# Half of one tap of a deformable convolution: four gathers replaced by matrix products with row and column hats

## The chip, the cores and the metric

The program runs on all 8 cores of one Trainium2 chip, the same code on each core, one image of the batch per core. The metric is the device time of the slowest core in microseconds; the number quoted for a kernel is the median of several executions.

## The reference, cut to what matters

Four layers follow each other on an image of 128 channels and 32x32 pixels: an attention with two 3x3 convolutions, a position attention, a gated scan on a pooled image, and a deformable convolution block. The change lies in the last, whose core is below (h has 32 channels; tap k has its base shift ky, kx and, for each pixel, an offset and a mask that are computed from h).

```python
off = conv3x3(h, woff) + boff
o = off[:, :18].reshape(B, 9, 2, H, W); mask = sigmoid(off[:, 18:])
y = o[:, :, 0] + base_y;  x = o[:, :, 1] + base_x
samp = bilinear(h, y, x) * mask            # four neighbours, zero outside the image
out = einsum('bckhw,ock->bohw', samp, w2)  # 9 taps, 32 -> 32 channels
```

Then batch norm and relu, a 1x1 convolution back to 128 channels, batch norm, the residual, relu.

## The kernel before, in words

The five engines have one instruction list each, written out by hand, and wait for each other on semaphores; an engine executes its list strictly in order. There is no planner. Everything up to the deformable block (matrix products with float32 split into high and low parts, softmax, scan) is untouched but for the names of some semaphores.

The deformable block, in the order of the code:

- h stands in `S4` with a border of one pixel, four copies of the 32 channels shifted by (0 or 1) rows and columns, so that a column of `S4` holds the four neighbours of a pixel. ACT (L920) and DVE (L1219) write it out of PSUM. PE transposes it in nine tiles (L736), ACT (L922, L926) and DVE (L1221) copy them to `quads`, and SP stores them to a table in HBM in three pieces (L277): one row of 128 numbers per pixel, its 2x2 neighbourhood times 32 channels.
- PE computes the offsets in two halves of 512 pixels (L743), ACT adds the bias (L924, L928, to `off4`), PE turns them to pixels on the partitions (`offset_columns`, L751), and DVE works out, for each half, the table row of each pixel and tap (L1229 to L1243, `ix`) and the four bilinear weights times the mask (L1246 to L1255, `wq`); the mask's sigmoid is on ACT (L931).
- POOL issues the gathers (L352 to L359): nine taps times eight tiles of 128 pixels, 72 indirect DMAs, each of which fetches 128 table rows of 512 bytes into its own place in `G`. The list `parts` (L217) groups them: two parts of four tiles a tap, and for the last tap 4, 2, 1 and 1. Each part has a semaphore. POOL's last work before is the residual sum `res` (L349). The first gather waits for the first half's `ix` and for all three pieces of the table; the fifth waits for the second half's `ix`.
- DVE, for each part in order (L1258 to L1268): waits for the gathers, multiplies by the four weights (L1262), sums the four neighbours (L1265), and transposes in 32x32 blocks (L1268) into `flipped[k]`.
- PE multiplies `flipped[k]` by the tap's weights and accumulates nine taps in one bank (L770). Then ACT applies batch norm and relu (L935), PE the 1x1 convolution in four matmuls (L777), DVE and ACT add the residual and finish (L1273, L938), and SP and ACT store the two halves of the output.

The loop on POOL that the change shortens:

```python
for n, (k, a, b) in enumerate(parts):
    if k == 0: pool.wait_ge(S["ix"], a // HT + 1)
    if n == 0: pool.wait_ge(S["table_in"], 16 * 3)
    for t in range(a, b):
        pool.indirect_dma_start(G[:, k, t, :], None, table, IndirectOffsetOnAxis(
            ap=ix[:, TAPS * t + k:TAPS * t + k + 1], axis=0)).then_inc(gathered[n], 16)
```

Of the kernel before, what the change touches and what calls it, by code (L numbers as in the profile page):

```python
# [14 lines left out]
N = H * W  # L15
# [14 lines left out]
OFFS = 2 * TAPS + TAPS  # L30
h2, w2 = H // 2, W // 2
# [9 lines left out]
        ("c1b", 1), ("c2b", 1), ("gnw", 1), ("gnb", 1), ("bd", 1), ("bv", 1), ("boff", 1), ("own", 1),  # L41
        ("bn1", 4), ("bn2", 5), ("bn3", 4)]
# [14 lines left out]
def build(nc, x, first, rest, convs, masks, table, out):  # L57
    with ExitStack() as ctx:
# [130 lines left out]

        coden = wt[:, AT_REST["coT"][0]:AT_REST["coT"][0] + C + 1]  # L190
# [17 lines left out]
        for n in ("x_in x_in1 wa_in wb_in wt_in c1_in c2_in zeroed wh wl wv_ps vb_ps vb_sb xh xl xsum kvt_ps kvt_sb "  # L208
                  "fold vbn sq4 ksq krn kn q_ps qh ql qsq qss_ps nrow rvr_ps rrow kv_ps m2_sb u_ps rden at at_ps "
                  "c1h c1l c2h c2l   ah al c1_ps hh hl "  # L210
                  "c2_ps x1 x1h x1l consts bias_ps bnv bnr krt gn_rt tap_ps Ya Yv f_ps fh fl f1T_ps f1T_sb s_ps mx "
                  "nmh nml nmrow_ps nmrow nmlow st_ps e pv_ps U zt_ps rec zs zb_ps x2a x2 stats pooled stat pivot_ps pivot gn_ps dev gnv gn "
                  "y0 wy gate_ps gate y1 es y2 dv_ps dl scan_in scan yg z2_ps zp up rs res w1s w1c_ps w1c w1_ps s4a s4v "
                  "tab_ps quads_a quads_v table_in off4_ps off4 offT_ps w2d "
                  "ixs wt1 em wq ix corner gw sm flip conv_ps h3 w3_ps o ob stored").split():
            S[n] = ctx.enter_context(nc.semaphore("s_" + n))
        parts = [(k, a, b) for k in range(TAPS) for a, b in (((0, 4), (4, 8)) if k < TAPS - 1 else ((0, 4), (4, 6), (6, 7), (7, 8)))]  # L217
# [65 lines left out]
        def _(pool):  # L283
# [67 lines left out]

            for n, (k, a, b) in enumerate(parts):  # L352
                if k == 0:
                    pool.wait_ge(S["ix"], a // HT + 1)
                if n == 0:
                    pool.wait_ge(S["table_in"], 16 * 3)
                for t in range(a, b):
                    pool.indirect_dma_start(G[:, k, t, :], None, table, bass.IndirectOffsetOnAxis(  # L358
                        ap=ix[:, TAPS * t + k:TAPS * t + k + 1], axis=0)).then_inc(gathered[n], 16)  # L359

        @block.tensor
        def _(pe):
# [28 lines left out]
            mm(bank(7)[:, 0:C], vec("vb").to_broadcast([128, 128]), w("rwT"), start=True, stop=True).then_inc(S["vb_ps"], 1)  # L391
# [72 lines left out]
            def first_conv():  # L464

                banks, n = (4, 5), [0, 0]

                def taps_of(h, dys, i, j):
                    for dy in dys:
                        for dx in range(3):  # L470
                            tap = 3 * dy + dx
                            m = mm(bank(banks[h]), c1[:, i, tap * C:(tap + 1) * C],  # L472
                                   attn[:, j, dy + HR * h:dy + HR * h + HR, dx:dx + W], start=n[h] == 0, stop=n[h] == 26)
                            n[h] += 1
                    return m
# [12 lines left out]
                taps_of(0, (0, 1, 2), 1, 0).then_inc(S["c1_ps"], 1)  # L488
                taps_of(1, (0, 1, 2), 0, 0)
                taps_of(1, (0, 1, 2), 0, 1)  # L490
                taps_of(1, (0, 1, 2), 1, 0).then_inc(S["c1_ps"], 1)

            def conv(cw, banks, high, low, done):

                for h in range(2):
# [4 lines left out]
                    for p, (group, wparts, j) in enumerate(parts):  # L500
                        need = h + 1 if p < 2 and h == 0 else 2
                        pe.wait_ge(S[(high, low)[j]], need)
# [6 lines left out]
                    m.then_inc(S[done], 1)  # L509
# [10 lines left out]
            conv(c2, (6, 7), "hh", "hl", "c2_ps")  # L520
# [188 lines left out]
            mm(y1, aa, m9, start=False, stop=True).then_inc(S["y1"], 1)  # L709
            mm(bank(4)[:, 0:NP], w("winG"), y0, start=True, stop=True).then_inc(S["gate_ps"], 1)  # L710
# [36 lines left out]

            def offset_columns(h):
# [14 lines left out]
            offsets(1)  # L763
            offset_columns(1)


            pe.wait_ge(S["w2d"], 5)
            for k in range(TAPS):
                pe.wait_ge(S["flip"], 2 * k + 2 + 2 * (k == TAPS - 1))
# [10 lines left out]
        def _(act):  # L780
# [12 lines left out]
            act.wait_ge(S["vb_ps"], 1)  # L793
# [47 lines left out]
            for h in range(2):  # L841
                act.wait_ge(S["c1_ps"], 2)
                a_(attn[:, 0, inner_rows(h), 1:W + 1], image(bank(4 + h), W), ACT.Identity, bias=vec("c1b")).then_inc(S["hh"], 1)  # L843
# [59 lines left out]
            act.wait_ge(S["y1"], 1)  # L903
            a_(es, y1, ACT.Sigmoid, scale=gs[:, 11:12]).then_inc(S["es"], 1)
            act.wait_ge(S["gn"], 5)
            act.wait_ge(S["gate_ps"], 1)
            a_(gate, bank(4)[:, 0:NP], ACT.Sigmoid, scale=gs[:, 11:12], bias=gs[:, 10:11]).then_inc(S["gate"], 1)
            act.wait_ge(S["dv_ps"], 1)
            a_(dl, bank(6)[:, 0:NP], ACT.Sigmoid, bias=vec("bd")).then_inc(S["dl"], 1)
# [19 lines left out]
            for h in range(2):  # L929
                act.wait_ge(S["ixs"], 7 * h + 1)  # L930
                a_(em[:, HT * h:HT * h + HT, :], turned(h)[:, :, 18:27], ACT.Sigmoid).then_inc(S["em"], 1)  # L931

# [10 lines left out]
        def _(dve):  # L943
# [92 lines left out]
            for h in range(2):  # L1036
                dve.wait_ge(S["hh"], h + 1)
                v.scalar_tensor_tensor(attn[:, 1, inner_rows(h), 1:W + 1], image(bank(4 + h), W), vec("c1b"),
                                       attn[:, 0, inner_rows(h), 1:W + 1].bitcast(F32), ALU.add, ALU.subtract).then_inc(S["hl"], 1)
# [20 lines left out]
            for h in range(2):  # L1060
                dve.wait_ge(S["c2_ps"], h + 1)
# [117 lines left out]
            dve.wait_ge(S["es"], 1)  # L1179
# [3 lines left out]
            dve.wait_ge(S["dl"], 1)  # L1183
# [12 lines left out]
            dve.wait_ge(S["gate"], 1)  # L1196
# [27 lines left out]
            base = w("base").rearrange("p (t k) -> p t k", t=T)  # L1224
            for h in range(2):
# [18 lines left out]
                                ALU.add).then_inc(S["ix"], 1)  # L1244
                dve.wait_ge(S["wt1"], h + 1)
# [10 lines left out]


# [19 lines left out]
def _columns(i, np):  # L1277
# [75 lines left out]
    r["base"] = full(base)  # L1353
    r["own"] = (8.0 * np.arange(128))[:, None]
# [43 lines left out]
```

## Time and profile before

| what | us |
|---|---|
| median of 3 runs | 224.88 |
| lowest and highest of them | 223.28, 225.26 |
| the profiled execution, its own time | 222.77 |
| its span on the slowest core (core 6) | 220.4 |
| spans of all eight cores | 217.2 to 220.4 |

The profile is of one execution. A span reaches from the first to the last instruction of a core. Times inside it count from the span's start. PE is TensorE's matmul, PEld its weight load, DVE is VectorE, ACT ScalarE, POOL GpSimd, SP SyncE; a q behind an engine is its queue. L12 is line 12 of the kernel. An indirect DMA on POOL is busy while its descriptors are made, not until its data land. PEclk is the clock granted to TensorE as a share of 2.4 GHz. A row is of core 6 unless its group names another.

### The profile page before, as it was taken

Reading aid. Unit: us, or ns where it says so; the run is one execution under the profiler, and the core shown is the slowest. Engines: PE = TensorE matmul, PEld = TensorE weight load, DVE = VectorE, ACT = ScalarE, POOL = GpSimd, SP = SyncE. Lnnn points to the kernel's source line nnn. Section 1 sums busy time; section 2 is a strip of 40 time slices with the busy share of each in tenths; the row PEclk is TensorE's granted clock in tenths of the full one; section 3 lists DMA queues with packets and bytes.
Section 4 is the critical chain, followed back from the end, with each engine's and each line's share of the span. In section 5 each row is a group of like instructions: output and inputs, shape, how many; then the busy total and the mean of one; then the engine's idle time right before and its main releaser. Section 6 shows DMA issues by size and latency. Waiting matters only on the chain.

```text
span 217.2 us, 1804 instructions; the slowest of 8 cores (217.2 to 220.4 us)
## 1 busy us (share of the span) xinstructions
PE 121.3 (56%) x613; PEld 75.6 (35%) x613; DVE 104.2 (48%) x239; ACT 50.0 (23%) x102; POOL 93.2 (43%) x115
## 2 busy tenths in 40 slices
PE   6969999999999989999884002022020202012040
PEld 4739877777635634573442000000000000000010
DVE  0683460523687852755548143633333544433622
ACT  2393411113666477432141000000000000000013
POOL 9914500000001500210032877777777878787600
PEclk9999999999999999999998555555555555555555
DMA  5591000000000000000012221111121112111202
GB/s 143 138 312 46 0 2 0 3 0 0 0 2 0 3 0 0 0 3 0 0 36 74 54 57 57 54 51 58 48 60 48 60 48 60 48 60 48 54 6 97
DMA packets 4827, 9.40 MB, mean 43 GB/s; under 512 B 1353, under 2 KB 2642, under 8 KB 4690
## 3 DMA queue, kind: packets, MB, share of 16 engines
q0 software_dynamic: 2304, 4.72, 7.4%
q1 hardware_dynamic: 2082, 3.91, 5.8%
q10 hardware_dynamic: 432, 0.66, 1.1%
q8 instruction: 5, 0.08, 0.1%
q14 instruction: 4, 0.03, 0.0%
HBM read 8.17 MB, written 1.11 MB: 43 GB/s over the span
## 4 chain that ended last, share of the span: by engine, by line
PE 41%; POOL 30%; issue 11%; DVE 8%; DMA 5%; ACT 4%; POOLq 1%; SPq 0%; DVEq 0%; ACTq 0%
POOL G L358 30%; PE psum L506 6%; PE psum L472 6%; PE psum L532 4%; PE psum L543 2%; DMA wa<-in_first 2%; PE psum L584 2%; PE psum L576 2%; PE psum L693 2%; PE psum L555 2%; PE psum L612 2%; PE psum L633 2%; DMA quad_table<-work 1%; DVE kvt L961 1%; DMA G<-quad_table,ix 1%
## 5 line engine op out<-in xcount | busy, mean ns | idle before, releaser
L358 POOL DMA_INDIRECT G<-quad_table,ix x72 | 68.2, 947 | 26.0 <-issue 19.2
L770 PE MATMUL psum<-E,Y 128*128 128x256 f32 x16 | 9.7, 712 | 73.7 <-issue 73.7
L1262 DVE TENSOR_TENSOR G<-G,psum 128x512 f32<-128x512 f32 (+2 forms) x20 | 12.7, 634 | 49.6 <-DMA G<-quad_table,ix 49.2
L770 PEld LDWEIGHTS psum<-E,Y 128*128 128x128 f32 x16 | 4.0, 312 | 78.8 <-issue 78.8
L935 ACT ACTIVATE kvt<-psum,bnb,bns 128x256 f32<-128x256 f32 x1 | 0.6, 565 | 92.0 <-PE psum L770 92.0
L326 POOL TENSOR_TENSOR G<-G 9x256 f32<-9x256 f32 x1 | 0.6, 633 | 45.2 <-ACT G L872 45.2
L1265 DVE TENSOR_REDUCE kvt<-G 128x128 f32<-128x512 f32 (+2 forms) x20 | 18.6, 932 | 0.7
L506 PE MATMUL psum<-attn,c 128*128 128x512 f32 x54 | 13.4, 408 | 0.4 <-ACT attn L843 0.4
L472 PE MATMUL psum<-attn,c 128*128 128x512 f32 x54 | 13.6, 410 | 0.0
L506 PEld LDWEIGHTS psum<-attn,c 128*128 128x128 f32 x54 | 10.1, 189 | 3.4 <-issue 0.5
L472 PEld LDWEIGHTS psum<-attn,c 128*128 128x128 f32 x54 | 10.1, 190 | 2.7
L1089 DVE TENSOR_REDUCE mx<-psum 128x1 f32<-128x1024 f32 x8 | 9.3, 1219 | 1.3 <-PE psum L555 1.3
L349 POOL TENSOR_TENSOR res<-x 128x512 f32<-128x512 f32 x2 | 2.7, 1331 | 15.0 <-DVE x L1213 15.0
L532 PE MATMUL psum<-x1p,wf 128*96 128x512 f32 x36 | 9.1, 411 | 0.0
L612 PE MATMUL psum<-xs,identr 128*128 128x512 f32 x25 | 8.9, 434 | 0.0
L340 POOL TENSOR_TENSOR work<-x 128x128 f32<-128x128 f32 (+1 forms) x3 | 1.6, 544 | 15.7 <-DVE x L1127 12.9
L576 PE MATMUL psum<-f 96*128 96x512 f32 x16 | 7.0, 453 | 1.0 <-ACT f L878 0.8
L1077 DVE COPY Y<-psum 32x512 f32<-32x512 f32 (+3 forms) x9 | 5.9, 654 | 2.3 <-PE psum L532 2.0
L532 PEld LDWEIGHTS psum<-x1p,wf 128*96 128x96 f32 x36 | 5.9, 164 | 3.0
L315 POOL TENSOR_TENSOR c<-G,c 128x1152 fp32r<-128x1152 f32 x1 | 2.6, 2637 | 7.4 <-ACT c L829 7.4
L612 PEld LDWEIGHTS psum<-xs,identr 128*128 128x128 f32 x25 | 4.6, 188 | 3.3 <-issue 2.6
L382 PE MATMUL psum<-ones 128*128 128x256 f32 x12 | 5.1, 571 | 1.2 <-POOL ones L285 1.0
(250 smaller groups left out, 241.1 us busy)
## 6 DMA issues: line engine op xcount, KB each, us to landing
wt<-in_rest SPq DMA_DIRECT2D x1, 1307.5 KB, 9.8
G<-in_convs SPq DMA_DIRECT2D x2, 576.0 KB, 5.9
G<-quad_table,ix POOLq DMA_INDIRECT x72
xin<-in_x SPq DMA_DIRECT2D x2, 256.0 KB, 4.9
wa<-in_first ACTq DMA_DIRECT2D x1, 256.5 KB, 4.7
quad_table<-work SPq DMA_DIRECT2D x1, 256.0 KB, 3.0
out_x<-res SPq DMA_DIRECT2D x1, 256.0 KB
out_x<-res ACTq DMA_DIRECT2D x1, 256.0 KB
```

The lines of the kernel that those rows point to most:

```text
L358: pool.indirect_dma_start(G[:, k, t, :], None, table, bass.IndirectOffsetOnAxis(ap=ix[:, TAPS * t + k:TAPS * t + k + 1], axis=0)).then_inc ...
L382: mm(bank(3)[:, 0:256], ones[:], ones[:].unsqueeze(1).to_broadcast([128, 2, 128]), start=True, stop=True)
L472: m = mm(bank(banks[h]), c1[:, i, tap * C:(tap + 1) * C], attn[:, j, dy + HR * h:dy + HR * h + HR, dx:dx + W], start=n[h] == 0, stop=n[h] ...
L506: m = mm(bank(banks[h]), cw[:, i, tap * C:(tap + 1) * C], attn[:, j, dy + HR * h:dy + HR * h + HR, dx:dx + W], start=n == 0, stop=n == 26)
L532: m = mm(bank(3 * h + n)[0:96, :], wf[:, i, dx].rearrange("p y r -> p (y r)"), x1p[:, part, image_rows(h), c0:c0 + W], start=dx == 0 and p ...
L576: mm(softmax_bank(T * g + 1 + j), f3[:, 128 * j:128 * (j + 1)], half_of(f2, g), start=True, stop=True)\
L612: mm(bank(b), identr[:], half_of(xs[:, 0, :], 0), start=True, stop=True)
L770: mm(bank(2)[:, 0:T * CB], w2d[:, k, :], flipped[k], start=k == 0, stop=k == TAPS - 1).then_inc(S["conv_ps"], 1)
L1077: v.tensor_copy(Y[s, i, to, :], image(bank(3 * h + n)[s, :], W)[:, fr, :]).then_inc(S["Yv"], 1)
L1089: v.tensor_reduce(mx[:, t:t + 1], bank(b, 2), AX_X, ALU.max).then_inc(S["mx"], 1)
L1262: v.tensor_tensor(four, four, wq[:, a:b, k, :].unsqueeze(3).to_broadcast([128, b - a, 4, CB]), ALU.mult).then_inc(S["gw"], 1)
L1265: v.tensor_reduce(part.rearrange("p (t c) -> p t c", c=CB), four.rearrange("p t g c -> p t c g"), AX_X, ALU.add)\
```

## The change

`DENSE = ((4, 0),)` names tap 4, first half of the pixels (512 pixels, 16 rows). For it the bilinear sample is written as a product. Let p run over the 1024 pixels of h, in eight tiles of four image rows. The weight of source pixel p for output pixel q is hat(x(q) - column of p) times hat(y(q) - row of p) times the mask of q, with hat(d) = max(0, 1 - |d|); the sample is the image (32 channels by 1024 pixels) times that matrix. What is done:

- `parts` leaves out (4, 0, 4): 19 parts in place of 20, 68 gathers in place of 72.
- POOL, between `res` and the gathers, copies the middle of `S4` (32 partitions, 32x32) to `hplain`, after waits for both of ACT's and the one of DVE's writes of `S4`.
- PE: `picked` broadcasts one row of `off4` to 128 partitions, three times (x offset, y offset, mask; 128x128 by 128x512 in float32), into banks 5, 6 and 7, once the table's tiles have left them; the first stands between `offsets(1)` and `offset_columns(1)`, the other two behind the latter. Then eight transposes turn `hplain` (`image_turned`), and `sampled` does eight products of 128x128 by 128x512 in float32, each after DVE's product of its tile. The loop over the nine taps follows these in PE's list; tap 4 waits for `dense` as well.
- ACT, behind the mask of the first half: Abs and Relu of the column distances (128x512), the dense mask's Sigmoid (128x512), then for eight tiles Abs (with the tile's row as bias) and Relu (128x512 each, bias from a column of ones), and after the eight products four copies of 32x512 into `flipped[4]`.
- DVE: the column distances (128x512, PSUM plus a constant), behind the first half's `ix` and ahead of the second half's index work; the row offsets (128x512) behind the second half's `ix`; the weights `wq` of both halves behind that, where before each half had its weights right behind its `ix`; then a copy of the turned image out of PSUM (128x256, written four times over, 1024 columns), the product of column hat and mask, and eight products of row hat and column hat (128x512, both inputs in SBUF), each after its hat on ACT. Only then the loop over the parts.
- The constants `rest` grow by 56 columns (28.7 KB on the 1307.5 KB of L267). Ten semaphores are merged into others with the same order of waits (for instance `es`, `gate` and `dl` into `gates`), and as many new ones come.

The core of the diff:

```diff
+DENSE = ((4, 0),)
+        hatx = (x1f0[:, 0:HALF], G4[:, 0:HALF])
+        hatm = (x1f0[:, HALF:N], G4[:, HALF:N])
+        disty = (kvf[:, 1536:2048], Yff[:, 2304:2816])
+        haty = [work[:, 1536 + HALF * k:2048 + HALF * k] for k in range(4)] + [kvf[:, 1024:1536]]
+        himg = Yf[:, 0, :].rearrange("p (t a c) -> p t a c", t=T, a=4)
+        hplain = x3[0:CB].rearrange("p a b -> p (a b)")
         parts = [(k, a, b) for k in range(TAPS) for a, b in (...)
+                 if (k, a // HT) not in DENSE]
@@ POOL
+            pool.wait_ge(S["res"], 2)
+            pool.wait_ge(S["s4a"], 2)
+            pool.wait_ge(S["s4v"], 1)
+            g.tensor_copy(image(hplain, W), S4[0:CB, 1:H + 1, 1:W + 1]).then_inc(S["plain"], 1)
@@ PE
+            def picked(n, first, last):
+                k, h = DENSE[n]
+                for a in range(first, last):
...
+                    o = (2 * k + 1, 2 * k, 2 * TAPS + k)[a]
+                    mm(bank(5 + a), w("sum4")[:, o:o + 1].to_broadcast([128, 128]), half_of(off4, h), start=True, stop=True)\
+                        .then_inc(S["picks"], 1)
+            def image_turned():
+                pe.wait_ge(S["plain"], 1)
+                for t in range(T):
+                    m = nc.tensor.transpose(bank(3)[:, CB * t:CB * (t + 1)], hplain[:, 128 * t:128 * (t + 1)], w("ident")[0:CB, 0:CB])
+                m.then_inc(S["himg_ps"], 1)
+            def sampled(n):
+                pe.wait_ge(S["himg"], 1)
+                pe.wait_ge(S["em"], 2)
+                for t in range(T):
+                    pe.wait_ge(S["near"], 11 * n + 4 + t)
+                    mm(bank(n), himg[:, t].rearrange("p a c -> p (a c)"), haty[(T * n + t) % 5],
+                       start=t == 0, stop=t == T - 1).then_inc(S["dense_ps"], 1)
             offset_columns(0)
             offsets(1)
+            pe.wait_ge(S["quads_a"], 2)
+            pe.wait_ge(S["quads_v"], 1)
+            picked(0, 0, 1)
             offset_columns(1)
+            picked(0, 1, 3)
+            image_turned()
+            for n in range(len(DENSE)):
+                if n:
+                    picked(n, 0, 3)
+                sampled(n)
             for k in range(TAPS):
-                pe.wait_ge(S["flip"], 2 * k + 2 + 2 * (k == TAPS - 1))
+                pe.wait_ge(S["flip"], sum(part[0] <= k for part in parts))
+                pe.wait_ge(S["dense"], 4 * sum(item[0] <= k for item in DENSE))
@@ ACT
+            def column_hats(n):
+                act.wait_ge(S["near"], 11 * n + 1)
+                a_(hatx[n], hatx[n], ACT.Abs).then_inc(S["hat"], 1)
+                act.wait_ge(S["hat"], 19 * n + 1)
+                a_(hatx[n], hatx[n], ACT.Relu, scale=-1.0, bias=ones[:, 0:1]).then_inc(S["hat"], 1)
+            def dense_mask(n):
+                act.wait_ge(S["picks"], 3 * n + 3)
+                a_(hatm[n], bank(7), ACT.Sigmoid).then_inc(S["hat"], 1)
+            def row_distances(n, t):
+                u = T * n + t
+                act.wait_ge(S["near"], 11 * n + 2)
+                if u >= 5:
+                    act.wait_ge(S["dense_ps"], u - 4)
+                a_(haty[u % 5], disty[n], ACT.Abs, bias=w("down")[:, t:t + 1]).then_inc(S["hat"], 1)
+            def row_hats(n, t):
+                act.wait_ge(S["hat"], 19 * n + (4 if t == 0 else 3 + 2 * t))
+                a_(haty[(T * n + t) % 5], haty[(T * n + t) % 5], ACT.Relu, scale=-1.0, bias=ones[:, 0:1]).then_inc(S["hat"], 1)
+            masks_of(0)
+            column_hats(0)
+            masks_of(1)
+            dense_mask(0)
+            for n in range(len(DENSE)):
...
+                row_distances(n, 0)
+                for t in range(1, T):
+                    row_distances(n, t)
+                    row_hats(n, t - 1)
+                row_hats(n, T - 1)
+            for n, (k, h) in enumerate(DENSE):
+                act.wait_ge(S["dense_ps"], T * (n + 1))
+                for a in range(4):
+                    r = slice(32 * a, 32 * a + 32)
+                    a_(image(flipped[k][r, 128 * h:128 * h + 128], 32), image(bank(n)[r, :], 128)[:, :, r], ACT.Copy).then_inc(S["dense"], 1)
@@ DVE
+            def column_distances(n):
+                dve.wait_ge(S["picks"], 3 * n + 1)
+                v.tensor_tensor(image(hatx[n], W), image(bank(5), W),
+                                w("gx")[:, W * n:W * (n + 1)].unsqueeze(1).to_broadcast([128, HR, W]), ALU.add).then_inc(S["near"], 1)
+            def row_offsets(n):
+                dve.wait_ge(S["picks"], 3 * n + 2)
...
+            def hats(n):
+                dve.wait_ge(S["hat"], 19 * n + 3)
+                v.tensor_tensor(hatx[n], hatx[n], hatm[n], ALU.mult).then_inc(S["near"], 1)
+                dve.wait_ge(S["near"], 11 * n + 3)
+                for t in range(T):
+                    dve.wait_ge(S["hat"], 19 * n + (6 + 2 * t if t < T - 1 else 19))
+                    y = haty[(T * n + t) % 5]
+                    v.tensor_tensor(y, y, hatx[n], ALU.mult).then_inc(S["near"], 1)
                 v.tensor_scalar(ix[:, HT * 9 * h:HT * 9 * (h + 1)], ixf[:, ts].rearrange("p a b -> p (a b)"), vec("own"), None,
                                 ALU.add).then_inc(S["ix"], 1)
+                if h == 0:
+                    column_distances(0)
+            row_offsets(0)
+            for h in range(2):
+                ts = slice(HT * h, HT * h + HT)
                 dve.wait_ge(S["wt1"], h + 1)
...
+            dve.wait_ge(S["himg_ps"], 1)
+            v.tensor_copy(himg, bank(3)[:, 0:T * CB].rearrange("p (t c) -> p t c", t=T).unsqueeze(2).to_broadcast([128, T, 4, CB]))\
+                .then_inc(S["himg"], 1)
+            for n in range(len(DENSE)):
...
+                hats(n)
```

## Rows read from the trace of the kernel before

**Rows 1.** The chain that ended last, in order of time: start, us, what.

```profile
115.83 2.35 DMA quad_table<-work
...
118.22 0.79 issue
...
120.48 0.94 POOL G L358
121.43 0.30 issue
```

**Rows 2.** Line 358 alone: the gathers on POOL, nanoseconds; idle before them.

```profile
L358 POOL DMA_INDIRECT G<-quad_table,ix x72: 940/944/1168, 119.0 to 207.9; - x72
...
  issue: 21.6, 71
```

**Rows 3.** Timeline of the gather stage: start us, us, engine line, idle before.

```profile
124.23 0.94 POOL L358 DMA_INDIRECT G<-quad_table,ix  x1 [0.30 <-issue]
...
125.97 0.69 DVE L1262 TENSOR_TENSOR G<-G,psum 128x512 f32<-128x512 f32 x1 [4.17 <-DMA G<-quad_table,ix]
...
180.58 0.69 DVE L1262 TENSOR_TENSOR G<-G,psum 128x512 f32<-128x512 f32 x1 [2.83 <-DMA G<-quad_table,ix]
181.30 1.02 DVE L1265 TENSOR_REDUCE kvt<-G 128x128 f32<-128x512 f32 x1
...
182.35 0.31 DVE L1268 STREAM_TRANSPOSE E<-kvt 128x128 f32<-128x128 f32 x1
...
207.88 0.94 POOL L358 DMA_INDIRECT G<-quad_table,ix  x1 [0.30 <-issue]
```

**Rows 4.** Timeline ahead of the gathers, 111 to 121 us.

```profile
111.45 1.28 POOL L349 TENSOR_TENSOR res<-x 128x512 f32<-128x512 f32 x1 [0.36 <-DVE x L1213]
...
112.67 0.43 ACT L920 ACTIVATE S<-psum 128x306 f32<-128x306 f32 x1 [1.34 <-PE psum L633]
...
114.69 0.69 DVE L1221 COPY work<-psum 128x512 f32<-128x512 f32 x1 [1.94 <-PE psum L736]
...
117.51 0.24 DVE L1243 TENSOR_SCALAR ix<-ixf,wt 128x36 uint32<-128x36 f32 x1
...
117.75 1.07 PE L751 MATMUL psum<-wt,xin 128*128 128x27 f32 x8 [0.81 <-ACT xin L928]
...
120.39 0.31 DVE L1243 TENSOR_SCALAR ix<-ixf,wt 128x36 uint32<-128x36 f32 x1
```

**Rows 5.** Line 334 alone: POOL's copies to 32 partitions, ns min/median/max.

```profile
L334 POOL COPY Y<-wt x4: 413/418/425, 74.7 to 76.1; 32x288 f32<-32x288 f32 x4
```

**Rows 6.** Groups of instructions by line and form: busy us, mean ns.

```profile
L770 PE MATMUL psum<-E,Y 128*128 128x256 f32 x16 | 9.7, 711 | 75.3 <-issue 66.6 <-DVE E L1268 8.7
...
L948 DVE TENSOR_TENSOR x1p<-x,x1p 128x512 fp32r<-128x512 f32 x2 | 1.4, 692 | 1.5 <-ACT x1p L847 1.5
...
L847 ACT ACTIVATE x1p<-x 128x512 fp32r<-128x512 f32 x2 | 1.3, 646 | 13.2 <-DVE x L1062 13.2
```

**Rows 7.** Stages: busy us of each engine, PEclk, DMA share, GB/s.

```profile
112.00:119.00 7.00, 6.02 (x53) 3.32 (x45) 4.01 (x20) 2.76 (x6) 0.73 (x1) 1.00 0.27 84
119.00:130.00 11.00, 0.00 (x0) 0.00 (x0) 4.61 (x20) 0.20 (x1) 8.55 (x9) 0.55 0.21 46
```

**Rows 8.** Lines 1213 (DVE) and 310 (POOL) alone, ns min/median/max.

```profile
L1213 DVE SCALAR_TENSOR_TENSOR x<-work x4: 418/423/1497, 108.9 to 109.9; 128x256 f32<-128x256 f32 x4
...
L310 POOL TENSOR_TENSOR G<-G x2: 456/722/987, 9.6 to 10.8; 128x128 f32<-128x128 f32 x2
```

**Rows 9.** What the other engine did during the long ones of rows 8, timeline.

```profile
109.70 1.39 POOL L349 TENSOR_TENSOR res<-x 128x512 f32<-128x512 f32 x1 [14.69 <-DVE x L1213]
...
10.79 0.68 DVE L948 TENSOR_TENSOR xs<-xin,xs 128x512 fp32r<-128x512 f32 x1
```

**Rows 10.** Timeline of core 7: a gather that starts inside a DVE instruction.

```profile
119.38 0.25 DVE L1241 SCALAR_TENSOR_TENSOR ixf<-ixf,wt,vv 128x36 f32<-128x36 f32 x1
119.46 0.99 POOL L358 DMA_INDIRECT G<-quad_table,ix  x1 [0.27 <-issue]
```

More of the change, by code:

```diff
@@ L207, in build @@
         S = {}
-        for n in ("x_in x_in1 wa_in wb_in wt_in c1_in c2_in zeroed wh wl wv_ps vb_ps vb_sb xh xl xsum kvt_ps kvt_sb "
+        for n in ("x_in x_in1 wa_in wb_in wt_in c1_in c2_in zeroed wh wl wv_ps  vb_sb xh xl xsum kvt_ps kvt_sb "
                   "fold vbn sq4 ksq krn kn q_ps qh ql qsq qss_ps nrow rvr_ps rrow kv_ps m2_sb u_ps rden at at_ps "
-                  "c1h c1l c2h c2l   ah al c1_ps hh hl "
-                  "c2_ps x1 x1h x1l consts bias_ps bnv bnr krt gn_rt tap_ps Ya Yv f_ps fh fl f1T_ps f1T_sb s_ps mx "
+                  "c1h c1l c2h c2l   ah al c_ps   "
+                  " x1 x1h x1l consts bias_ps bnv bnr krt gn_rt tap_ps Ya Yv f_ps fh fl f1T_ps f1T_sb s_ps mx "
                   "nmh nml nmrow_ps nmrow nmlow st_ps e pv_ps U zt_ps rec zs zb_ps x2a x2 stats pooled stat pivot_ps pivot gn_ps dev gnv gn "
-                  "y0 wy gate_ps gate y1 es y2 dv_ps dl scan_in scan yg z2_ps zp up rs res w1s w1c_ps w1c w1_ps s4a s4v "
+                  "y0 wy   ygate_ps gates  y2 dv_ps  scan_in scan yg z2_ps zp up rs res w1s w1c_ps w1c w1_ps s4a s4v "
                   "tab_ps quads_a quads_v table_in off4_ps off4 offT_ps w2d "
-                  "ixs wt1 em wq ix corner gw sm flip conv_ps h3 w3_ps o ob stored").split():
+                  "ixs wt1 em wq ix corner gw sm flip conv_ps h3 w3_ps o ob stored picks near hat himg himg_ps dense_ps dense plain").split():
             S[n] = ctx.enter_context(nc.semaphore("s_" + n))
-        parts = [(k, a, b) for k in range(TAPS) for a, b in (((0, 4), (4, 8)) if k < TAPS - 1 else ((0, 4), (4, 6), (6, 7), (7, 8)))]
+        parts = [(k, a, b) for k in range(TAPS) for a, b in (((0, 4), (4, 8)) if k < TAPS - 1 else ((0, 4), (4, 6), (6, 7), (7, 8)))
+                 if (k, a // HT) not in DENSE]
         gathered = [ctx.enter_context(nc.semaphore(f"s_gathered{n}")) for n in range(len(parts))]
@@ L501, in conv @@
                         need = h + 1 if p < 2 and h == 0 else 2
-                        pe.wait_ge(S[(high, low)[j]], need)
+                        pe.wait_ge(S[("ah", "al")[j]], 2 + need)
                         for dy, dx in group:
@@ L508, in conv @@
                                 n += 1
-                    m.then_inc(S[done], 1)
+                    m.then_inc(S["c_ps"], 1)
             pe.wait_ge(S["zeroed"], 4)
@@ L841, in _ @@
             for h in range(2):
-                act.wait_ge(S["c1_ps"], 2)
-                a_(attn[:, 0, inner_rows(h), 1:W + 1], image(bank(4 + h), W), ACT.Identity, bias=vec("c1b")).then_inc(S["hh"], 1)
+                act.wait_ge(S["c_ps"], 2)
+                a_(attn[:, 0, inner_rows(h), 1:W + 1], image(bank(4 + h), W), ACT.Identity, bias=vec("c1b")).then_inc(S["ah"], 1)
             act.wait_ge(S["zeroed"], 7)
@@ L1224, in _ @@
             base = w("base").rearrange("p (t k) -> p t k", t=T)
+            def column_distances(n):
[4 more added lines that the diff above has]
+                dve.wait_ge(S["picks"], 3 * n + 2)
+                v.tensor_tensor(image(disty[n], W), image(bank(6), W),
+                                w("gy")[:, HR * n:HR * (n + 1)].unsqueeze(2).to_broadcast([128, HR, W]), ALU.add).then_inc(S["near"], 1)
+            def hats(n):
[6 more added lines that the diff above has]
+                    v.tensor_tensor(y, y, hatx[n], ALU.mult).then_inc(S["near"], 1)
             for h in range(2):
```

59 lines of the change are left out of this document (39 added, 20 removed).

## The prediction

> **What bounds the kernel now.** I read the chain of waits first, from its end backwards. From 118 us to the last part the chain is the gathers: a gather holds POOL 0.94 us, 0.30 us of "issue" follows, the next comes [rows 1]. The view of line 358 alone says that all 72 look like that: median 944 ns, and 21.6 us of idle in 71 gaps, 0.304 each, with nobody waited for [rows 2]. So one gather costs 0.944 + 0.304 = 1.248 us, and the stage runs from 119.0 to 207.9 us because of their number alone. The timeline shows the other side of it: DVE waits for gathered data 2.8 to 4.2 us before each part, and a part takes it 2.08 us (180.58 to 182.66: product 0.69, sum 1.02, transpose 0.31) of the 5.0 us in which four gathers go out [rows 3]. DVE, PE and ACT have slack all through this stage. What sets its start is the table: the last piece lands at 115.83 + 2.35 = 118.2 us, 0.8 us later POOL starts [rows 1], while the first half's indices are ready at 117.75 and the second half's at 120.70 [rows 4].
>
> **The change part by part.**
>
> *Removed.* Four gathers: 4 x 1.248 = 4.99 us, all of it on the chain. What was late next behind a gather is the next gather: 68 are left, 84.9 us, against 19 x 2.08 = 40 us of DVE. The end (last part split in three, tap product, ACT, 1x1, store) is behind the last gather as before and only moves with it. DVE also loses one part, which costs nothing and gains nothing.
>
> *Before the gathers, POOL's copy.* It waits for ACT's second write of `S4`, done at 112.67 + 0.43 = 113.10, which is behind `res` (111.45 + 1.28 = 112.73) [rows 4]. No copy of 1024 elements is shown; the nearest is 32x288 in 0.418 us [rows 5], in proportion 1.5 us, and POOL's sum takes 1.28 us for 512 elements with two inputs, 2.6 us for 1024. It ends at 114.6 to 115.7, and the gathers wait for the table until 118.2: cost 0, with 2.5 us of cover left at the worse price. Who is queued behind it are only the gathers.
>
> *Before the gathers, PE and DVE.* `picked` goes ahead of `offset_columns(1)` and the column distances go ahead of the second half's indices. PE's first pick follows the offsets of the second half. The eight tap products at half the clock have two records of 0.71 us each for 256 columns [rows 6]; so 512 columns cost at most 2.8 us there, and about half of it, 1.4, at the full clock that is granted until 119 [rows 7]. `offset_columns(1)` stood at 117.75 behind the pick's start at about 117.0, so it moves by 0.7 (at most 2.1), and DVE adds one 128x512 sum, 0.69 as line 1221's copy [rows 4]. Second half's `ix` ready: 120.7 + 0.7 + 0.7 = 122.1, at worst 123.5. The fifth gather, which waits for it, went out at 124.23 [rows 3]. Cost 0, cover 0.7 us at worst. The table's copies on ACT and DVE stand ahead of all new work on their lists, and SP's queue has nothing new.
>
> *Beside the gathers, ACT and DVE.* From about 122.8 ACT has 16 hats of 128x512, 0.65 us each by its copy of that form [rows 6]: 10.3 us, to 133.1, and DVE's last of eight products ends 0.7 later, at 133.8. DVE's own additions ahead of that (two sums 1.4, the image copy of 1024 columns about 1.4 by twice line 1221, mask product 0.7) are shorter. Before, DVE took the first part at 125.97; now parts 0, 1 and 2 (ready at about 126, 131 and 136) wait, and it works them off at 2.08 each: 137.9 for two, 140.0 for three, and the fourth is ready at about 141. DVE is back in step some 60 us before the end, so all of this costs 0. If each of three changes of table on ACT were to add 1.3 us, it would be in step two parts later.
>
> *Beside the gathers, PE.* 3 picks, 8 transposes, 8 products of 512 columns; at the lower clock 8 x 2.8 = 22 us, from 124 to 147 at worst. PE's tap loop queues behind them, tap 0's data come at 133, but tap 4's only near 160 and the loop's end at 207. Cost 0. The four copies on ACT follow at once; nobody else wants ACT there.
>
> *The shared way into SBUF.* This is the one place where the added work can reach the gathers. The trace shows that POOL and DVE hold each other up: line 1213, a DVE instruction with two inputs in SBUF, takes 0.42 us, but 1.50 us where POOL's sum of line 349 runs beside it; line 310 on POOL takes 0.46, but 0.99 beside DVE's subtraction with two SBUF inputs [rows 8, 9]. The change puts nine products with two SBUF inputs beside the gathers (0.69 each [rows 6]), where before line 1262 has one input in PSUM. For a gather the nearest row is core 7's second: it starts inside such an instruction of 0.25 us and takes 0.99 instead of 0.944 [rows 10]: plus 0.05. Bounds: 0 below (no gather in the list is shorter than 940 ns, so a gain is excluded), 9 x 0.69 = 6.2 us above, if every product keeps a gather out for its whole length. By the nearest row 9 x 0.05 = 0.45, and as the products run about half of the time (0.69 of every 1.3 us) I take 0.3.
> The Trainium skill (SBUF — State Buffer, section "Who interferes with whom") speaks against the change here: a DVE instruction with two SBUF inputs and a GpSimd instruction that reads SBUF take the shared pair for the whole instruction, and the second is blocked until the first is done. The trace agrees for rows 8; for gathers it is the second rival below, where 4.99 shrinks to 1.5.
>
> *Sum.* -4.99 + 0.3 = -4.7 us. Against the profiled execution, 220.4 of span and 2.4 around it: 222.77 - 4.7 = 218.1. That execution lies 2.1 us under the median of the runs; the mean of all four times is 224.05, and the forecast is for a median of such runs: 224.05 - 4.7 = 219.4 us. With the median itself it would be 220.2.
>
> **The rivals.**
>
> *The start slips.* POOL's copy reads SBUF from 113.1 to 114.6 or 115.7, and line 1221, which writes the middle of the table, starts at 114.69 in that time. If it is held like line 1213 until the copy's end, the table and all gathers come 1.0 us later: -3.7, 220.4 us. Against it: line 1221 reads PSUM and has no second input, unlike the instructions of rows 8.
>
> *Gathers and products take turns.* If a gather as a whole and a product as a whole exclude each other, a gather and its product need 0.944 + 0.692 = 1.64 us in place of 1.248, for nine products 9 x 0.39 = 3.5 us: -1.5, 222.6 us, no measurable change (1% is about what a measurement of this kernel can tell from none). For it: line 1213 waited nearly a whole POOL sum. Against it: core 7's gather and line 1241 overlapped for 0.17 us and the gather grew by 0.05.
>
> *DVE keeps POOL out, slower than before.* Each of the nine products and the image copy holds a gather for its full length, and the gather's own 0.944 comes after it: 9 x 0.69 + 1.4 = 7.6 us in the stretch from 124 to 134, which is 2.6 more than the four gathers give: 226.7 us. The place is POOL's list at the hats, and it decides from 0.5 us of hold per instruction on. For it: line 310 was held 0.53 by an instruction of 0.68. Against it: the same row of core 7.
>
> *The change doesn't do what it says* (the dense tap late, so that PE waits at tap 4) would need `dense` after 160 us; it is due at 135 to 148. I give it nothing.
>
> **How the numbers follow.** Forecast as it stands 0.80; the start slips 0.07; taking turns 0.08; DVE keeps POOL out 0.05. Faster by over 1% (under 222.6 by 224.88) hold the first two, 0.87; within 1% the third, 0.08; slower the last, 0.05. The range holds the first two: from 217.3 (profiled time minus the whole 4.99, and 0.5 for the spread of executions) to 221.6 (224.88 - 3.7, and 0.4 for the runs up to 225.26), 0.87 of the chance; the outer cases stay outside.
>
> **What would show it right or wrong.** Right: 68 gathers at 1.25 us, the first still at about 119, the last at about 203 us; the table's landing unmoved; POOL's copy over before 116; hats done at about 134 and DVE waiting for gathers again by the fourth or fifth part; the tail as long as before. Wrong: gathers of over 1.1 us between 124 and 134 us (the port), a first gather at 120 (the start), DVE without idle before its parts far beyond 145 us (hats dearer than thought), or the fifth gather waiting for `ix`.

## The result and the profile after

The kernel after takes 221.31 us (median of 4 runs, 220.59 to 221.47; the profiled execution 221.2) beside 224.97 of the kernel before (median of 4 runs): ratio 0.9846, 95% interval 0.9804 to 0.9888, that is 3.7 us less. A second set (e8 below) gave 221.17 beside 224.32, 0.9843 [0.9787, 0.9899]. It is faster, by 3.2 to 3.7 us and not by the 4.7 forecast. Times here and below are medians of all runs of a kernel, while ratios and intervals leave out its slow runs, in which one of the chip's two dies (cores 0 to 3 and 4 to 7) took over 1% longer at a lower granted clock or the time was over 1.5% above the fastest.

The view of line 377, the gathers, on core 2, the slowest core of the profiled execution (nanoseconds min/median/max; then its idle time):

```profile
L377 POOL DMA_INDIRECT G<-quad_table,ix x68: 943/947/1398, 121.8 to 207.0; - x68
...
  issue: 20.4, 67
```

68 gathers as meant, with the median and the gap of before [rows 2]; but the longest is 1398 ns where it was 1168 (then it was the first gather), and the first starts at 121.8 where it was 119.0. Not all of the second difference is the change's: POOL's sums, the last work ahead of the stage, end between 111.1 and 112.7 us on the eight cores before and between 110.2 and 113.7 after. The table therefore has distances, from the timelines and packets of all eight cores, as their means:

| mean of 8 cores, us | before | after | after, second execution (e8) |
|---|---|---|---|
| end of POOL's sums (L349, now L363) to the first gather | 6.44 | 7.89 | 7.82 |
| of this: table's first packet to its last | 3.34 | 4.86 | 4.80 |
| first gather to the end of the last | 88.61 | 84.65 | 84.36 |
| of this: gather time over 0.944 each, first gather left out | 0.02 | 0.98 | 0.69 |
| last gather's end to the span's end | 11.60 | 11.71 | 11.81 |
| span | 218.41 | 216.16 | 216.40 |

Four gathers less are -4.95 us (e4 below); 1.4 are lost ahead of the first gather, 0.7 to 1.0 within the stage, 0.1 to 0.2 behind it. Sum -2.4 and -2.7. The mean span fell a little less, by 2.25 and 2.0, because in these executions the sums end 0.15 and 0.65 us later than before; the median by core over all runs of the second set fell by 2.9. The time of the slowest core fell by more than the distances add up to (3.7 and 3.2); why it did is not shown. The cores are not alike either: the gap between gathers is 0.30 us on the even cores and 0.27 on the odd ones, so in the kernel before the stage takes 89.8 to 90.0 us on the former and 87.3 to 87.4 on the latter.

The first loss. Timeline of core 2 ahead of the gathers, to set against [rows 4]:

```profile
112.39 1.27 POOL L363 TENSOR_TENSOR res<-x 128x512 f32<-128x512 f32 x1 [0.36 <-DVE x L1307]
114.15 1.03 POOL L369 COPY x<-S 32x1024 f32<-32x1024 f32 x1 [0.49 <-ACT S L974]
115.63 0.69 DVE L1315 COPY work<-psum 128x512 f32<-128x512 f32 x1 [1.95 <-PE psum L755]
121.79 1.17 POOL L377 DMA_INDIRECT G<-quad_table,ix  x1 [6.61 <-DVE ix L1356]
```

POOL's copy takes 1.03 us and is over before DVE copies the table's middle, which takes its 0.69 as before: neither is late. The view names DVE's `ix` as what ended POOL's idle time, but line 377's first gather waits only for the first half of `ix` (118.69) and for the table. The DMA view of core 2 from 114 to 122 us has the table (KB, us from issue to landing):

```profile
q8 instruction: 1, 0.02, 1.3%
...
quad_table<-work SPq DMA_DIRECT2D x1, 128.0 KB, 4.2
```

The last piece lands 4.2 us after its issue, 2.35 before [rows 1]. And there is a packet that the kernel didn't issue: 16 KB of instructions, TensorE's by all signs, as edits of TensorE's list alone move it (e2). The windows of core 2 show what it does (us, PE, PEld, DVE, ACT, POOL busy, PEclk, DMA share, GB/s):

```profile
117.30:118.90 1.60, 1.60 (x12) 0.51 (x4) 1.29 (x8) 0.78 (x2) 0.00 (x0) 1.00 0.81 237
118.90:119.10 0.20, 0.20 (x5) 0.20 (x3) 0.13 (x1) 0.00 (x0) 0.00 (x0) 1.00 0.02 3
119.10:120.60 1.50, 1.50 (x9) 1.02 (x9) 1.29 (x5) 0.87 (x2) 0.00 (x0) 1.00 0.07 16
```

A DMA share of 0.07 is about one engine of sixteen. By the packets of the trace the instruction packet starts at 117.40 and takes 1.70 us; 1150 of the table's 1200 packets are through at 118.74, nothing moves until that packet is done, and the last 50 come after it one by one, from 119.08 to 120.58, as they would if they stood behind it on one engine. On all eight cores it lies in the time of the table's last piece (114.1 to 117.4). In the kernel before it comes at 132.6 to 134.1, right behind tap 0's product, when no table is stored. The Trainium skill (Runtime: NRT & Kernel Launch, section "Instruction fetch mechanics") has instructions refilled in blocks of 16 KiB by the sequencer's own DMA queue, at a cost that is mostly hidden. The trace agrees with the block's size (16,384 bytes, five per execution) and not with the cost here: 1.4 us on the path.

The second loss. Gathers beside the hats, core 2:

```profile
125.43 0.68 DVE L1331 TENSOR_TENSOR x<-x 128x512 f32<-128x512 f32 x1
125.77 1.16 POOL L377 DMA_INDIRECT G<-quad_table,ix  x1 [0.30 <-issue]
126.15 2.50 DVE L1336 TENSOR_TENSOR work<-work,x 128x512 f32<-128x512 f32 x4
...
127.24 1.02 POOL L377 DMA_INDIRECT G<-quad_table,ix  x1 [0.30 <-issue]
...
132.21 0.69 DVE L1336 TENSOR_TENSOR work<-work,x 128x512 f32<-128x512 f32 x1 [1.01 <-issue]
132.32 1.40 POOL L377 DMA_INDIRECT G<-quad_table,ix  x1 [0.30 <-issue]
133.91 1.30 DVE L1336 TENSOR_TENSOR work<-work,x 128x512 f32<-128x512 f32 x2 [1.01 <-ACT work L1002]
134.02 1.40 POOL L377 DMA_INDIRECT G<-quad_table,ix  x1 [0.30 <-issue]
...
139.60 0.69 DVE L1388 TENSOR_TENSOR G<-G,psum 128x512 f32<-128x512 f32 x1 [0.40 <-DMA G<-quad_table,ix]
```

A gather that starts while a product of two SBUF operands runs is held, and by an exact amount: from 0.12 us into the gather to the product's end. 132.21 + 0.69 - (132.32 + 0.12) = 0.46, and 0.944 + 0.46 = 1.40. 125.43 + 0.68 - (125.77 + 0.12) = 0.22: 1.16. So it goes for the gathers held on all cores, to within 0.02 us apart from two of 0.04 that no product explains: 29 of 536 in this execution, 0.27 us in the mean and 0.49 at most. A product that starts during a gather doesn't lengthen it: the one of 127.24 is held 0.08 by the product under way and not by the next, and seven gathers into which a product started within the first 0.04 us took 0.94 to 0.95. The last row shows DVE waiting for gathers again from its third part on.

### The profile page after: what moved, and what is told of

Read it like the earlier page. It is cut to its first block, busy times and chain, and to the rows that moved or that the text cites. A ratio compares the mean times of both kernels' runs of the same rounds, so it can differ in the third digit from the quotient of the medians.

```text
span 219.4 us, 1907 instructions; the slowest of 8 cores (214.2 to 219.4 us)
## 1 busy us (share of the span) xinstructions
PE 137.3 (63%) x643; PEld 83.3 (38%) x643; DVE 110.5 (50%) x248; ACT 63.1 (29%) x125; POOL 91.8 (42%) x112
## 4 chain that ended last, share of the span: by engine, by line
PE 47%; issue 26%; DVE 10%; POOL 9%; DMA 3%; ACT 3%; DVEq 0%; ACTq 0%
POOL G L377 9%; PE psum L525 6%; PE psum L491 6%; PE psum L551 4%; PE psum L824 3%; PE psum L562 2%; DMA wa<-in_first 2%; PE psum L631 2%; DVE kvt L1391 2%; PE psum L603 2%; PE psum L595 2%; PE psum L712 2%; PE psum L574 2%; PE psum L652 2%; DMA G<-quad_table,ix 1%
## 5 line engine op out<-in xcount | busy, mean ns | idle before, releaser
L377 POOL DMA_INDIRECT G<-quad_table,ix x68 | 65.7, 967 | 27.0 <-issue 20.4
L1388 DVE TENSOR_TENSOR G<-G,psum 128x512 f32<-128x512 f32 (+2 forms) x19 | 12.0, 629 | 39.0 <-DMA G<-quad_table,ix 39.0
L1391 DVE TENSOR_REDUCE kvt<-G 128x128 f32<-128x512 f32 (+2 forms) x19 | 17.6, 928 | 0.7
L789 PE MATMUL psum<-work,Y 128*128 128x512 f32 x14 | 9.1, 807 | 4.8 <-DVE work L1336 4.8
L631 PE MATMUL psum<-xs,identr 128*128 128x512 f32 x25 | 9.7, 466 | 0.0
L363 POOL TENSOR_TENSOR res<-x 128x512 f32<-128x512 f32 x2 | 2.7, 1332 | 16.3 <-DVE x L1307 16.3
L789 PEld LDWEIGHTS psum<-work,Y 128*128 128x128 f32 x14 | 3.6, 264 | 9.4 <-issue 8.4
L631 PEld LDWEIGHTS psum<-xs,identr 128*128 128x128 f32 x25 | 5.1, 208 | 3.5 <-issue 2.6
```

The lines of the kernel that those rows point to most:

```text
L631: mm(bank(b), identr[:], half_of(xs[:, 0, :], 0), start=True, stop=True)
L789: mm(bank(n), himg[:, t].rearrange("p a c -> p (a c)"), haty[(T * n + t) % 5], start=t == 0, stop=t == T - 1).then_inc(S["dense_ps"], 1)
L1388: v.tensor_tensor(four, four, wq[:, a:b, k, :].unsqueeze(3).to_broadcast([128, b - a, 4, CB]), ALU.mult).then_inc(S["gw"], 1)
L1391: v.tensor_reduce(part.rearrange("p (t c) -> p t c", c=CB), four.rearrange("p t g c -> p t c g"), AX_X, ALU.add)\
```

## The experiments

**e4: the kernel before without four gathers.** What four gathers are worth with nothing in their place; the first half of tap 4 is left out of the result.

```diff
         parts = [(k, a, b) for k in range(TAPS) for a, b in (...)
+                 if (k, a) != (4, 0)]
-                pe.wait_ge(S["flip"], 2 * k + 2 + 2 * (k == TAPS - 1))
+                pe.wait_ge(S["flip"], sum(part[0] <= k for part in parts))
```

> The kernel before without the four gathers of tap 4, first half, and without DVE's part for them; nothing takes their place, so that half of tap 4 is left out of the result. PE's instructions stay as they were. Theory (number of gathers times their pitch): minus 4 x 1.25 = 5.0 us, about 220.0 us, 0.978 of the kernel before, with the table's last piece at 2.4 us and no long gather. Rival (the end is set by something that the gathers hide): the saving is well under 4 us, as in the changed kernel.

219.27 us beside 224.27, 0.9747 [0.9692, 0.9803]: -5.0. The gathers on core 6 (line 359 here):

```profile
L359 POOL DMA_INDIRECT G<-quad_table,ix x68: 940/944/1167, 117.7 to 201.6; - x68
```

The stage takes 83.66 us in the mean of the cores, 4.95 less than 88.61, and the table lands as before (3.30). So this is the whole of what the change could give. By the time, 1.3 to 1.8 us of it are missing in the kernel after; by the distances, 2.3 to 2.6.

**e3: one operand of the hat products in PSUM.** The same nine products, but none with two operands in SBUF.

```diff
-a_(hatm[n], bank(7), ACT.Sigmoid)
+a_(bank(7), bank(7), ACT.Sigmoid)
-v.tensor_tensor(hatx[n], hatx[n], hatm[n], ALU.mult)
+v.tensor_tensor(bank(5), hatx[n], bank(7), ALU.mult)
-v.tensor_tensor(y, y, hatx[n], ALU.mult)
+v.tensor_tensor(y, y, bank(5), ALU.mult)
```

> The changed kernel with the dense mask and the masked column hat in PSUM (banks 7 and 5), so that each of DVE's nine hat products has one input in SBUF and one in PSUM. Theory (shared way into SBUF): only a second SBUF input holds a gather up; then behind the first gather none takes over 1.0 us, where the changed kernel has three to five of 1.02 to 1.44 us a core, and 0.6 to 1.5 us of POOL's time go: about 220.3 us. Rival (the gathers are held by the busy stretch as a whole, whatever the inputs): the long gathers stay and the time is 221.3.

Line 377 on core 4:

```profile
L377 POOL DMA_INDIRECT G<-quad_table,ix x68: 940/945/1168, 119.3 to 203.1; - x68
```

The long gathers are gone on every core (none over 0.97 behind the first), and the stage takes 83.65 us, the 83.66 of e4. The products cost the gathers nothing but through the second SBUF operand. The first gather is as late as in the kernel after (7.76). The time, 220.99 us [0.9763, 0.9904], doesn't show the full 1.0 (220.3 was expected): cores 1 and 3 were held by some 5 us behind the last gather, on which more at e5.

**e2: the instruction load moved.** 72 instructions that only wait for something long done are put into TensorE's list ahead of the stage, so that TensorE comes earlier to the count of instructions at which the load falls.

```diff
+def passed(n):
+    for _ in range(n):
+        pe.wait_ge(S["zeroed"], 1)
...
+passed(36)
 pe.wait_ge(S["gn"], 3)
...
 running(5, 8)
+passed(36)
```

(four such places; two waits make one instruction)

> The changed kernel with 72 such waiting instructions on PE, so that the same load comes some 72 instructions of PE's list earlier, ahead of the table's last two pieces. Code position: the last piece lands in 2.4 us again, the gathers start 1.2 to 1.8 us earlier behind the table's first issue, and the time falls by as much against the changed kernel, to about 219.8 us, 0.977 of the kernel before. Rival (the dense work slows the table): the piece still takes 3.6 us or more and the time stays at 221.3.

DMA view and POOL's timeline of core 2:

```profile
quad_table<-work SPq DMA_DIRECT2D x1, 128.0 KB, 2.5
```

```profile
109.50 1.28 POOL L363 TENSOR_TENSOR res<-x 128x512 f32<-128x512 f32 x1 [0.36 <-DVE x L1316]
111.27 1.03 POOL L369 COPY x<-S 32x1024 f32<-32x1024 f32 x1 [0.49 <-ACT S L983]
117.22 1.17 POOL L377 DMA_INDIRECT G<-quad_table,ix  x1 [4.92 <-DMA quad_table<-work]
```

The load falls at 110.6 to 114.5 us, ahead of the table's last piece; that takes 2.5 us again, the table 3.34, and the first gather starts 6.48 us behind the sums, 6.44 in the kernel before, with the copy of line 369 and the picks where they were. So the load is the whole of the first loss, and the change's own work ahead of the gathers costs nothing. The time was 221.0 us [0.98, 0.9901], no better than that of the kernel after (219.8 was expected); core 3 was held behind the last gather here too, by 5.5 us.

**e1: the same in the kernel before**, 36 instructions in the four places of e2, to bring the load into the table's time there.

> The kernel before, with 36 more instructions on PE that only wait for a semaphore long reached, spread over four places between 95 and 110 us where PE waits anyway. Theory (code position): the changed kernel starts its gathers late because one 16 KB load of PE's instructions, which in the kernel before came at about 134 us, falls among the packets of the table's last piece. Then here, without any of the dense work, that load moves to about 115 us, the last piece takes 3.6 to 4.1 us from issue to landing in place of 2.4, the first gather comes 1.2 to 1.8 us later behind the table's first issue, and the time rises by as much, to about 226.4 us. Rival (the dense work itself slows the table, by POOL's copy or PE's picks): the piece stays at 2.4 us and the time at 225.

224.75 us, 1.0015 [0.9982, 1.0048]. The load stayed behind tap 0's product, at 131.8 to 134.3 us, so the edit missed its aim and tells nothing on the delay. It does show that in this kernel 36 more instructions ahead do not move the load.

**e5: TensorE's program made longer behind the stage's begin**, in the kernel before:

```diff
 mm(bank(2)[:, 0:T * CB], w2d[:, k, :], flipped[k], ...)
+if k == 0:
+    for _ in range(144):
+        pe.wait_ge(S["zeroed"], 1)
```

> The kernel before, with 72 instructions that only wait for something long done, put into TensorE's list behind the product of tap 0, where TensorE idles for 10 us: nothing ahead of the gathers is moved, only TensorE's program is as long as that of the kernel after (1343 instructions against 1341; before has 1271). If the 16 KB instruction load belongs to the length of TensorE's program (it comes when a fixed place of the program is passed, and only where enough of the program lies behind it): the fifth load falls at 114 to 118 us in place of 133, among the packets of the table's last piece, which takes 3 to 4 us in place of 2.4; from the residual's end to the first gather 7.2 to 7.9 us in place of 6.4, and the time is 0.7 to 1.5 us over the kernel before. If the load follows the instructions already run alone (the rival): it stays at 133, the table's last piece takes 2.4 us, and the time is that of the kernel before within 0.4 us.

The load stayed behind tap 0's product, at 131.0 to 136.5 us: its place isn't set by the program's length. What sets it in the kernel before I don't know; in the kernel after, it follows the instructions ahead of it (e2, e9).

The time, 233.51 us (1.0446 [1.0396, 1.0496]), fits neither theory. TensorE's tap products on core 0, and all of them on core 7:

```profile
141.45 1.19 PE L770 MATMUL psum<-E,Y 128*128 128x256 f32 x2 [8.70 <-DVE E L1271]
151.66 1.22 PE L770 MATMUL psum<-E,Y 128*128 128x256 f32 x2 [9.02 <-DVE E L1271]
```

```profile
132.60 1.19 PE L770 MATMUL psum<-E,Y 128*128 128x256 f32 x2 [14.46 <-issue]
210.69 4.70 PE L770 MATMUL psum<-E,Y 128*128 128x256 f32 x14 [76.90 <-issue]
```

The 72 instructions came 0.11 us apart on core 0. On core 7 the first 18 did so as well, but most of the others came 1.45 apart, so that all of them took 79 us. Cores 4 to 7 had this (spans 225 to 231), cores 0 to 3 none of it (217 to 220, as before). On cores 4 to 7 the trace also holds only some 800 records of semaphore updates up to 200 us, against some 1700 on the others. Such a die, with half its records missing, is there in every profiled execution, before's too; which die it is differs between the kernels' runs. In e2, e3, e6, e7 and e9 cores of that die, and of that die alone, were held behind or late in the stage; in the kernel after itself by 1.6 us at most (cores 1 and 3 in e8). The chip alone doesn't make it: e1 to e4 ran on one chip, and there e2 and e3 were held and e1 and e4 were not. That the recording of the instructions makes the hold fits all of this, but no run here takes the recording away, so it stays a guess. The experiments below are therefore read on the other die as well, by the median of each core over all runs, beside the same cores of the kernel before.

**e6: both mends** (e3's edit and e2's).

> The kernel after with both mends: the mask and the masked column hat in PSUM, so that the hat products read one operand from SBUF, and 72 waiting TensorE instructions ahead of the stage, so that the instruction load falls before the table's last piece. If the two losses are these and add up: no gather over 0.97 us behind the first, the stage of gathers 83.65 us (88.6 before), 6.4 us from the residual's end to the first gather, and the mean span of the cores 4.9 us under that of before (213.5 beside 218.4), so 219.3 to 220.2 for the slowest core. If something else sets the end (rival): the stage is as short, but the mean span stays over 215, the loss standing behind the last gather (tail over 12.3 us in place of 11.6).

Both mends came out as distances: stage 83.67 us, no held gathers, 6.60 to the first gather. Cores 0 to 3 end at 213.1 to 215.0 us beside 217.9 to 219.9, 4.7 less. But cores 5 and 7 were held by 7 us, and the time is 223.26 us, 0.9959 [0.992, 0.9997]: slower than the kernel after. The signs of the rival are there, a mean span of 216.4 and a mean tail of 13.2 us, but cores 5 and 7 alone make them: the tail is 11.4 to 11.7 on the other six. On undisturbed cores the losses add up; the time doesn't show it.

**e8 and e9: the kernel after again, and e3's edit with 8 filler products fewer**, so that the load moves without an added instruction. A filler is a TensorE product whose result nobody reads; it keeps the engine busy.

```diff
-early()
...
-early()
...
-running(4, 3)
+running(4, 1)
...
-running(5, 8)
+running(5, 4)
```

> The kernel after, unchanged, beside the next kernel on one chip. In its own profile no core is held behind the last gather (11.4 to 12.0 us from the last gather's end to the span's end on every core), while the variants so far were held by 5 to 20 us there, on cores of one die alone, the die whose records of semaphore updates are broken off. If those holds come from what the variants changed, this kernel shows none on any chip: all cores within 2 us of one another, 221.3 us. If they come with the chip (rival), some cores are held here as well, by about 5 us.

> The kernel after with the mask and the masked column hat in PSUM, and with 8 of TensorE's filler products taken out (2 of the first 6, 2 of the 3 ahead of the transposed scores, 4 of the 8 behind the scan): 20 instructions fewer ahead of the stage and none more anywhere. If the place of the 16 KB instruction load follows the instructions ahead of it: it falls 20 instructions later in the list, at the picks behind the offsets' columns, some 1.5 to 3 us later than after's, when the table has landed; the table's last piece takes 2.4 us as before, from the residual's end to the first gather 6.4 to 6.6 us, no gather over 0.97 us behind the first, and the undisturbed cores end 2.4 us earlier than those of the kernel after on the same chip (218.9 us for the slowest, if no core is held). If the delay is the change's own (the copy on PoolE, the picks), and not the load's place, the first gather stays 7.9 us behind the residual and only 1.0 us is gained. Fewer fillers could cost clock ahead of the stage; that would show in the time of the residual's end, not in these distances.

e8 is in the table above. In e9 the load fell at 124.6 to 129.3 us, later than I expected, among the gathers, where it costs nothing; the table's last piece took 2.3 to 2.9 us and no gather but one of 0.98 was long. On cores 1, 4 and 5 the first gather came 6.3 us behind the sums. On the other five it came 7.7 to 8.2 behind, which was not expected and has another reason. Windows of core 0:

```profile
110.00:113.00 3.00, 1.82 (x16) 0.56 (x20) 2.14 (x4) 0.60 (x1) 2.17 (x2) 0.84 0.00 0
113.00:116.00 3.00, 3.00 (x23) 0.90 (x15) 0.51 (x1) 0.92 (x2) 1.52 (x2) 0.59 0.00 0
```

TensorE, with four fillers fewer ahead of it, was granted 0.59 of its clock while it made the table, near the lower of its two levels, 1.2 of 2.4 GHz (1.00 on core 1 in the same window), and the table's first packet left 1.3 us later behind the sums. All five late cores have such a stretch across the end of the sums; cores 1, 4 and 5 have none. The undisturbed cores 4 to 7 end 4.7 us under before, those of e8 3.0: 1.7 earlier than the kernel after, where 2.4 was expected. Cores 1 and 3 were held again; timeline of core 1 behind the last gather:

```profile
208.46 0.88 DVE L1397 SCALAR_TENSOR_TENSOR res<-psum,bns,res 128x256 f32<-128x256 f32 x2 [3.39 <-PE psum L829]
...
213.25 0.48 DVE L1397 SCALAR_TENSOR_TENSOR res<-psum,bns,res 128x256 f32<-128x256 f32 x1 [3.91 <-remote]
...
217.62 0.48 DVE L1397 SCALAR_TENSOR_TENSOR res<-psum,bns,res 128x256 f32<-128x256 f32 x1 [3.89 <-remote]
```

DVE waits 3.9 us twice though TensorE's last product ended at 208.4; undisturbed, the four take 1.66 together. The time was 223.56 us, 0.9876 [0.9807, 0.9944], where 218.9 was expected if no core is held. So e8's rival holds in part: the kernel after shows the same hold on the same two cores, but 1.6 us of it where e9 has 7 to 8.

**e7: both halves of tap 4 by hats**, on e6, 64 gathers: `DENSE = ((4, 0), (4, 1))`.

> As the kernel with both mends, and the other half of tap 4 sampled by hat products too: 64 gathers. If a gather removed is worth its 0.944 us and a gap as long as VectorE, ScalarE and TensorE keep up: the stage of gathers is another 4 x 1.24 = 5.0 us shorter (78.7 us), VectorE some 8 us later with its first part and back in step by the seventh or eighth, and the time 214.4 to 215.4 us. If the second half's ScalarE work (17 instructions of 0.71 us and the table switch beside the first half's) or VectorE's backlog is now the bound (rival): the last products stand over 3 us behind the last gather, and the time is over 217 us.

The stage took 78.73 us, as the first theory had it, and cores 0 to 3 end at 208.5 to 211.2 us, 9.1 under before. Cores 4 to 7 were held by 10 to 20 us in every run, and the time is 231.88 us, where 214.4 to 215.4 was expected; no ratio can be given. No version that computes everything was faster on its slowest core than the kernel after by more than the intervals.

## Why the prediction was right or wrong

The call (faster) and the main mechanism were right: the stage is a count of gathers, and four fewer are -4.95 us (e4), forecast -4.99. Two other terms of the sum were too small. The measured 221.31 is 1.9 above the 219.4: 0.9 of that is the base, 224.05 where the kernel before measured 224.97, and 1.0 is the gain, 3.7 where 4.7 was forecast. That the time lies within the range is in part luck. The distances measured give -2.4 to -2.7, which from the forecast's own base is 221.4 to 221.7, at the range's upper end of 221.6; the slowest core gained more than that, for a reason that is not known.

- **"The table's landing unmoved", start of the gathers at cost 0: failed, +1.4 us.** Each step that I priced there cost nothing, as forecast: POOL's copy took 1.03 us (1.5 to 2.6 allowed) and was hidden, line 1315 was not held, and the second half's `ix` was in time (all 67 gaps between gathers are "issue"). What I left out is what another instruction list does by itself: TensorE's 16 KB load came into the table's last piece, which e2 shows by moving it away. The rival "the start slips" had the right place and a time within 0.9 us, 220.4, but by another mechanism, which did not happen.
- **"The shared way into SBUF", 0.3: mis-sized, 0.7 to 1.0 us.** The mechanism is the one named. The price per product came from core 7's row, a gather 0.05 us longer beside line 1241 [rows 10]. But 0.05 is what was left of that instruction: 119.38 + 0.25 - (119.46 + 0.12) = 0.05. The same row, read with its times, gives the rule; beside a product of 0.69 us, 0.57 us of starting times hold a gather, by 0.28 in the mean, and with a gather each 1.25 us that is an estimate of 9 x 0.57 / 1.25 x 0.28 = 1.2 us, above the measured 0.7 to 1.0 but nearer than 0.3. The Trainium skill (SBUF — State Buffer, section "Who interferes with whom") has whoever comes first keep the shared pair for its whole instruction. The traces agree for the product that is under way when a gather starts. But no product took over 0.73 us beside a gather (0.69 without), and a product that comes later does nothing to the gather, so the two rivals that let gathers and products exclude one another (222.6 and 226.7) fell.
- **ACT, DVE and PE beside the gathers, 0: right.** The hats' last product ended at 135.2 us on core 2 (133.8 forecast, where the stage began earlier), and DVE was back in step at its third part, 139.60.
- **The end moves with the last gather, 0: nearly**, 0.1 to 0.2.

## What to carry to other kernels

Price a collision from the moment at which each side needs the resource, not from how much longer one neighbour happened to be; and where a product's operand can lie in PSUM, as in e3, the collision is gone at no cost seen here. After any change of an engine's instruction list, look where its instruction loads fall: here one packet of 16 KB delayed the store beside it by 1.5 us. In the kernel after, 72 instructions more or 20 fewer ahead of the load moved it; in the kernel before, 36 more did not (e1), so where it falls has to be read from the trace. Compare distances on all cores, and not only the slowest, when the gain sought is a few us.

## What the runs showed of the hardware that I had not expected

An indirect gather on POOL was held by a DVE product of two SBUF operands only when the product was already under way at the gather's start: the first 0.12 us of the gather passed, and the rest came after the product's end. A product that started within the gather's 0.944 us, even 0.04 us behind its start, did nothing to it. An instruction load of 16 KB took 0.9 to 1.7 us and let a table of 576 KB, of whose last 128 KB it came in the way, land 1.5 us late. And on one die, that with the missing records, waiting instructions came up to 1.45 us apart in place of 0.11 (e5), and the holds on such dies hid a gain of 4.7 us that the other cores of e6 show.
